# Scoring two head groups at once by 64-row tiles of TensorE into two banks, in a decoder layer kernel

**Profile.** The page is one execution under the profiler, slowest core; times in us unless marked ns, Lnnn a source line. Parts: engine busy times, 40 slices in busy tenths (PEclk is TensorE's granted clock), DMA queues, the critical chain, the costliest instruction groups (busy, mean ns, idle before and its releaser), DMA issues. The chain is left out here.

```text
span 1301.8 us, 22065 instructions
## 1 busy us (share of the span) xinstructions
PE 1113.0 (85%) x6617; PEld 726.2 (56%) x6626; DVE 1073.2 (82%) x1549; ACT 911.9 (70%) x1998; POOL 928.0 (71%) x728
## 2 busy tenths in 40 slices
PE   5666789799989998899989998999899898858785
PEld 2344565556665665566656665666566665534353
DVE  3599899879988998779878987898789977437898
ACT  4456677758886888668767876787677765646685
POOL 3699998877988798769877887788788850002265
PEclk9788899999999999999989998999899999987998
DMA  5300300041004100400022002200230213100012
GB/s 188 147 1 1 148 24 5 9 169 28 9 10 169 27 10 9 170 23 10 9 109 86 10 9 106 74 9 9 77 104 9 76 29 113 36 25 1 1 49 81
DMA packets 50371, 70.87 MB, mean 54 GB/s; under 512 B 13008, under 2 KB 41040, under 8 KB 46160
## 3 DMA queue, kind: packets, MB, share of 16 engines
q1 hardware_dynamic: 50256, 69.47, 15.5%
HBM read 56.58 MB, written 8.65 MB: 50 GB/s over the span
## 5 line engine op out<-in xcount | busy, mean ns | idle before, releaser
L652 POOL TENSOR_TENSOR u<-v,Bb 128x512 f32<-128x512 f32 x512 | 657.0, 1301 | 151.2 <-DVE he L1064 147.7
L1064 DVE TENSOR_TENSOR_SCAN he<-bank,u 128x512 f32<-128x512 f32 x512 | 610.3, 1211 | 27.3 <-ACT bank L809 8.6
L809 ACT ACTIVATE bank<-dt,A 128x508 f32<-128x508 f32 x512 | 353.8, 696 | 140.7 <-DVE he L1064 134.3
L1376 PEld LDWEIGHTS bank<-identf,he 128*128 128x128 f32 x1792 | 218.7, 146 | 75.3 <-issue 53.7
L1376 PE MATMUL bank<-identf,he 128*128 128x128 f32 x1792 | 249.4, 281 | 12.4 <-POOL he L656 7.8
L832 ACT ACTIVATE Pr<-bank,nmax 128x128 f32<-128x128 f32 x512 | 146.4, 376 | 16.2 <-DVE nmax L1098 16.2
L1434 PE MATMUL bank<-KB,x1T 128*128 128x512 f32 x256 | 144.6, 648 | 6.2 <-ACT Pr L832 4.4
L1368 PE MATMUL bank<-xg,w_dt 128*128 128x512 f32 x256 | 119.4, 610 | 11.9 <-DVE zz L1032 9.1
L1098 DVE TENSOR_REDUCE nmax<-bank 128x4 f32<-128x512 f32 x128 | 86.4, 675 | 41.2 <-PE bank L1435 40.9
L1305 PE MATMUL bank<-xT,w_in 128*128 128x512 f32 x128 | 68.3, 660 | 27.4 <-DVE Va L1053 11.7
L838 ACT COPY PT<-bank 128x512 f32<-128x512 f32 x128 | 74.9, 585 | 22.6 <-PE bank L1446 22.6
(11 more groups left out here) (158 smaller groups left out, 1733.2 us busy)
## 6 DMA issues: line engine op xcount, KB each, us to landing
Bb<-b_rows SPq DMA_DIRECT2D x32, 1024.0 KB, 6.2
KB<-kT SPq DMA_DIRECT2D x512, 8.0 KB, 1.8
xT<-in_xT SPq DMA_DIRECT2D x8, 512.0 KB, 4.1
ctxT<-in_ctxT SPq DMA_DIRECT2D x8, 512.0 KB, 3.9
xres<-in_x SPq DMA_DIRECT2D x8, 512.0 KB, 5.9
x_rows<-x SPq DMA_DIRECT2D x32, 128.0 KB, 1.7
Bb<-x_rows SPq DMA_DIRECT2D x8, 512.0 KB, 6.5
xg<-in_w SPq DMA_DIRECT2D x2, 1024.0 KB, 6.7
```

The lines of the kernel that those rows point to most:

```text
L652: nc.gpsimd.tensor_tensor(u[:, n % 4, :], v[:, c % 2, :], Bb[:, n, :], ALU.mult).then_inc(u_done, 1)
L809: nc.scalar.activation(dA[n % 2][:, :].rearrange("p (b l) -> p b l", b=B)[:, :, 1:], dt[:, c % 2, :].rearrange("p (b l) -> p b l", b=B)[:, ...
L1064: nc.vector.tensor_tensor_scan(he[:, n % 8, :], dA[n % 2][:, :], u[:, n % 4, :], 0.0, ALU.mult, ALU.add)\
L1376: ins = mm(ysum[:, b * L:b * L + L], he[:, state, b * L:b * L + L], identf[:, :], is_transpose=True, start=False, stop=last and b == B - 1)
```

**Old kernel.**

| | before |
|---|---|
| median of three runs | 1304.24 us |
| the profiled execution's own time | 1303.59 us |
| its span in the trace | 1301.8 us |
| TensorE busy, products | 1113.0 us (85%) |
| VectorE busy | 1073.2 us (82%) |
| GpSimd busy | 928.0 us (71%) |
| ScalarE busy | 911.9 us (70%) |
| mean granted clock of TensorE, share of full | 0.952 |

**Computes.**

```python
x_ssm = silu(causal_conv4(x @ W_in.T)[first half]);  res = [second half]
dt = softplus(x_ssm @ W_dt.T + b_dt)
# per state n:  h_t = exp(dt_t * A_n) * h_(t-1) + dt_t * B_t,n * x_t ;  y = sum_n h + D * x
x = layernorm(x + (y * silu(res)) @ W_out.T)
# 16 heads of 16 features, ctx gives keys and values
scores = einsum('bhqd,bhkd->bhqk', q, k) / sqrt(16)
scores = where(causal, scores, -1e9)
x = layernorm(x + softmax(scores) @ v @ w_o + b_o)
x = layernorm(x + quant_linear(relu(quant_linear(x, w1, b1)), w2, b2))
```

**Patch.** Both halves of a 128-feature block are scored together: the mask is put first into two neighbouring banks by two 128-row products, and then two products of 64 rows each, at rows 0 to 63 and 64 to 127, add the scores to the two banks. `KB` holds half as much. One maximum goes over both banks. The exponentials of a bank are turned back into the same bank. The residual and value products, which had used the former transposing bank and others, now use the two score banks and `ob`. The buffers of the silu (`zz`, `sg`) are doubled, and the steps of the silu, the attention, the sums and the fronts get new slots, with waits to fit.

```diff
-        zz = sb("zz", [P, 2, TOK])
-        sg = sb("sg", [P, 2, TOK])
+        zz = sb("zz", [P, 2, 2, TOK])
+        sg = sb("sg", [P, 2, 2, TOK])
...
-        KB = sb("KB", [P, 2, KM, HP, L])
+        KB = sb("KB", [P, 2, KM, HG, L])
...
-        sbank = bank[4]
-        pb, ob = bank[5], bank[6]
+        score = [bank[4], bank[5]]
+        both_scores = banks[:, 512 * 4:512 * 6].rearrange("p (h l) -> p h l", h=HP)
+        ob = bank[6]
...
-        SUM_AT = {0: 6, 2: 6, 3: 7, 4: 8, 5: 10, 6: 10, 7: 12, 8: 13, 10: 14, 11: 15, 12: 16, 13: 17, 14: 17, 15: 17}
+        SUM_AT = {0: 6, 2: 6, 3: 7, 4: 8, 5: 8, 6: 11, 7: 11, 8: 13, 10: 13, 11: 14, 12: 14, 13: 15, 14: 16, 15: 17}
-        FRONT_AT = (6, 19, 28, 40)
-        FRONT_PIECES = 12
-        SILU = (11, 10, 10, 10)
-        RES_AT = (2, 18, 30, 37)
-        RES_COPY = (4, 20, 32, 39)
-        RES_BANK = (ab, ab, sbank, ob)
-        V_AT = (17, 26, 33, 49)
-        V_BANK = (pb, fb, pb, pb)
+        FRONT_AT = (6, 19, 28, 42)
+        FRONT_PIECES = 6
+        SIGMOID_EXP, SIGMOID_CLIP = (19, 27, 35, 48), (21, 30, 38, 49)
+        SIGMOID_LN, SIGMOID_OUT, SILU = (23, 31, 39, 50), (26, 33, 42, 51), (28, 36, 44, 52)
+        RES_AT = ((16, 16), (23, 24), (32, 32), (39, 40))
+        RES_COPY = (18, 24, 34, 40)
+        RES_BANK = (score[0], ob, score[0], ob)
+        V_AT = (17, 33, 48, 49)
+        V_BANK = (score[1], score[1], score[0], score[1])
-        B_AT = 53
-        ATT_AT = (4, 20, 36, 52)
-        YT_AT = {5: 0, 20: 1, 22: 2, 35: 3}
+        B_AT = 55
+        ATT_AT = (5, 21, 37, 53)
+        YT_AT = {5: 0, 21: 1, 37: 2, 53: 3}
...
-        SCORES, MAXIMA, EXPS = (14, 17, 20, 23), (15, 18, 21, 24), (16, 19, 22, 25)
-        PT_FULL, PT_COPY, VALUES, OT_COPY = (18, 21, 24, 27), (19, 22, 25, 28), (20, 23, 26, 29), (21, 24, 27, 30)
+        SCORES, MAXIMA, EXPS = (14, 21), (15, 22), (16, 17, 23, 24)
+        PT_FULL, PT_COPY, VALUES, OT_COPY = (18, 19, 25, 26), (19, 20, 26, 27), (20, 21, 27, 28), (21, 22, 28, 29)
...
-                m, half = g // 2, g % 2
-                mm(sbank[:, :], qT[:, m, :], KB[:, b % 2, m, HG * half:HG * half + HG, :], start=True, stop=False)
-                mm(sbank[:, :], identb[:, :], mask[:, :].unsqueeze(1).to_broadcast([P, HG, L]), start=False, stop=True).then_inc(s_full, 1)
+            def scores(a, b, i, half_i, m, t, has_next):
+                score_banks_free(a, b, i, m, t, has_next)
+                for half in range(2):
+                    mm(score[half][:, :], identb[:, :], mask[:, :].unsqueeze(1).to_broadcast([P, HG, L]),
+                       start=True, stop=False)
...
+                for half in range(2):
+                    low, high = half * HG * DH, (half + 1) * HG * DH
+                    ins = mm(score[half][:, :], qT[low:high, m, :], KB[low:high, b % 2, m, :, :], start=False, stop=True)
+                ins.then_inc(s_full, 1)
...
+            def score_banks_free(a, b, i, m, t, has_next):
+                if m:
+                    pe.wait_ge(pt_copied, NG * i + 2)
+                    return
+                if b or not is_first(a):
+                    pe.wait_ge(pt_copied, NG * i)
+                if b < 2 and has_next:
+                    pe.wait_ge(res_copied, C * t.next().t + 2 * b + 1)
+                if b < 3 and t is not None:
+                    pe.wait_ge(v_copied, B * t.t + (1, 2, 4)[b])
...
-                    ins = nc.tensor.transpose(pb[:, h * L:h * L + L], Pr[:, g % 2, h, :], identf[:, :])
+                    ins = nc.tensor.transpose(score[g % 2][:, h * L:h * L + L], Pr[:, g % 2, h, :], identf[:, :])
...
-                    nc.vector.tensor_reduce(nmax[:, g % 2, :], sbank[:, :].rearrange("p (h l) -> p h l", h=HG),
-                                            AX.X, ALU.max, negate=True).then_inc(max_done, 1)
+                    nc.vector.tensor_reduce(nmax[:, m, :], both_scores, AX.X, ALU.max, negate=True).then_inc(max_done, 1)
```

More of the change, by code:

```diff
@@ L174, in decoder_layer @@
                           for s in range(2)] for at, n in ((288, 2), (304, 1), (312, 1)))
-        bank = [ctx.enter_context(nc.psum_tensor(f"bank{i}", [P, 512], fp32)) for i in range(8)]
+        banks = ctx.enter_context(nc.psum_tensor("banks", [P, 8 * 512], fp32))
+        bank = [banks[:, 512 * i:512 * i + 512] for i in range(8)]
         dA = [bank[0], bank[1]]
@@ L670, in step @@
                         drive(*at, first=not has_prev and at[0] is t)
[L671 to L674, removed]
+                    if has_next and p in SILU:
+                        silu(t.next(), SILU.index(p), has_prev)
                     at = dt_piece(p)
@@ new lines, in tap, with sigmoid_exp @@
+                act.wait_ge(xp_full, j + 1)
+                used = silu_before(f, chunk)
+                if used is not None:
+                    act.wait_ge(xg_done, used)
+                nc.scalar.activation(zz[:, chunk % 2, 0, :], fb[:, :], ACT.Identity, bias=cb[:, chunk:chunk + 1],
+                                     scale=cw[:, chunk, TAPS - 1:TAPS]).then_inc(x_tapped, 1)
+            def sigmoid_exp(f, chunk):
+                j = C * f.t + chunk
+                act.wait_ge(res_copied, j + 1)
+                act.wait_ge(conv_step, PAD * j + PAD)
+                nc.scalar.activation(sg[:, chunk % 2, :, :], zz[:, chunk % 2, :, :], ACT.Exp, scale=-1.0)\
+                    .then_inc(sg_exp, 1)
@@ L884, in step @@
                         for chunk, piece in front_pieces(p):
-                            front(t.next(), chunk, piece)
+                            if piece == 2:
+                                tap(t.next(), chunk)
+                        if p in SIGMOID_EXP:
+                            sigmoid_exp(t.next(), SIGMOID_EXP.index(p))
+                        if p in SIGMOID_LN:
+                            sigmoid_ln(t.next(), SIGMOID_LN.index(p))
+                        if p in SIGMOID_OUT:
+                            sigmoid_out(t.next(), SIGMOID_OUT.index(p))
                     if p - 1 in K_AT:
@@ L894, in _ @@
             for chunk, piece in first_front_pieces():
-                front(FIRST, chunk, piece)
+                if piece == 2:
+                    tap(FIRST, chunk)
                 if piece == FIRST_RES_COPY:
                     res_copy(FIRST, chunk, ab)
+                if piece == FIRST_EXP:
+                    sigmoid_exp(FIRST, chunk)
+                if piece == FIRST_LN:
+                    sigmoid_ln(FIRST, chunk)
+                if piece == FIRST_OUT:
+                    sigmoid_out(FIRST, chunk)
             b_copy(FIRST)
@@ L1137, in step @@
                         for chunk, piece in front_pieces(p):
-                            front(t.next(), chunk, piece)
+                            taps(t.next(), chunk, piece)
+                        if p in SIGMOID_CLIP:
+                            sigmoid_clip(t.next(), SIGMOID_CLIP.index(p))
                     at = dt_piece(p)
@@ L1145, in _ @@
             for chunk, piece in first_front_pieces():
[L1146 removed]
+                taps(FIRST, chunk, piece)
+                if piece == FIRST_CLIP:
+                    sigmoid_clip(FIRST, chunk)
             dve.wait_ge(consts_a, 1)
@@ L1316, in res_half, with res_bank_free @@
                     ins.then_inc(rp_full, 1)
[L1318 to L1330, removed]
+            def res_bank_free(t, chunk, has_prev, has_tail):
+                if chunk == 0:
+                    if has_tail:
+                        pe.wait_ge(pt_copied, NG * B * (t.t - 1) - 1)
+                    elif has_prev:
+                        pe.wait_ge(v_copied, B - 1)
+                if chunk == 1:
+                    if has_prev:
+                        pe.wait_ge(yt_copied, B * (t.t - 1) + 2)
+                    else:
+                        pe.wait_ge(b_copied, 1)
+                if chunk == 2:
+                    if has_prev:
+                        pe.wait_ge(pt_copied, NG * B * (t.t - 1) + 3)
+                    else:
+                        pe.wait_ge(res_copied, C * t.next().t + 1)
+                if chunk == 3:
+                    if has_prev:
+                        pe.wait_ge(yt_copied, B * (t.t - 1) + 3)
+                    else:
+                        pe.wait_ge(res_copied, C * t.next().t + 2)
             def values(t, b):
@@ L1340, in value_bank_free @@
             def value_bank_free(t, b, has_prev, has_tail):
-                if b == 0 and has_prev:
-                    pe.wait_ge(v_copied, B * t.t)
+                if b == 0:
                     if has_tail:
                         pe.wait_ge(pt_copied, NG * B * (t.t - 1))
+                    elif has_prev:
+                        pe.wait_ge(v_copied, B * t.t)
+                elif b == 2:
+                    if has_prev:
+                        pe.wait_ge(pt_copied, NG * (B * (t.t - 1) + 1) + 3)
+                    else:
+                        pe.wait_ge(res_copied, C * t.next().t + 3)
                 elif has_prev:
```

(65 more changed lines are left out.)

129 lines of the change are left out of this document (48 added, 81 removed).

**Effect.** New time over old: 1.0122, so slower.

The change made the kernel slower: 1319.18 us median of four runs (1315.67 to 1322.81) against 1303.72 us (1303.04 to 1304.31), a ratio of 1.0122 with a 95% interval of 1.0086 to 1.0159. The profiled execution took 1315.67 us and its span is 1313.9 us, 12.1 us above the span before.

What follows compares the result with a forecast made beforehand. TensorE, busy 126 to 131 of every 140 us, was taken to pace the scan stage; about two thirds of a 36 us saving on score products, 25 us, off 1304 gave 1279 us, between 1246 and 1314 us.

Steps and rivals of the forecast that it cites:

- The new order costs nothing in the likeliest case: Whole kernel: 1304 less 25 us is 1279 us, with no term added for the new banks, slots and waits.
- TensorE paces the scan stage, and relief there reaches the end: Scan stage: TensorE, busy 126 to 131 of every 140 us, sets the pace, so shorter score products shorten the kernel.
- The saving of 0.56 us for each of 64 pairs, 36 us: Score products: only two middle passes of a pair overlap, three passes of 0.56 us in place of four, 36 us less.
- The nearer 1255 us for full overlap: Score products: two groups' tiles wholly at once, 1.12 us a pair for 2.24, 72 us less, kernel nearer 1255 us.
- Two thirds of the relief reaches the end: Scan stage: about two thirds of 36 us shortens the kernel, VectorE having only some 12% idle and work staying coupled.
- The way to a slower time: Attention: chain holds both banks, TensorE stalls 0.7 us at 64 pairs without overlap, about 1350 us; half, 1326; slower has 0.25.

**Why the prediction was wrong.**

The prediction was 1279 us (1246 to 1314); the change took 1319 us. A group here is four heads, a pair is two groups, whose 64-row products the change issues together, and a pass is one of the two matmul records of a float32 product. Point by point:

- The new order costs nothing in the likeliest case: this is the step that failed. The forecast takes 25 us off for TensorE and adds nothing for the banks, slots and waits that the tiles need. With the score products put back to 128 rows, and all else as changed, the kernel took 1.0268 of the time before, 2.7% or 35 us more. The tiles gave 19 us of that back (1.0122), and 16 us of loss are left. The waits were read in inner stretches of the scan stage, where the same kernel is 1.5 us shorter than before, and the whole kernel was priced by them; in the last scan tile and after it, it is 26.5 us longer.
- TensorE paces the scan stage, and relief there reaches the end: right. With half of each score product left out in the old order (and the mask put first), TensorE had 52 us less to do and the kernel took 0.9824 of its time, 23 us less.
- The saving of 0.56 us for each of 64 pairs, 36 us: right in size, by luck. It was reasoned as three passes of 0.56 us in place of four. In fact two passes start 7 ns apart and 0.53 us later two more, and a pass over 128 rows costs 0.43 us from start to start and not 0.56, which was half of the length of two overlapping records. From the first mask product to what follows the pair, the median is 1.60 us with the tiles and 2.16 us with 128 rows in the same order: 0.56 us. The two errors cancel. The nearer 1255 us for full overlap had no such luck: the passes do run side by side, and the saving is still 36 us and not 72.
- Two thirds of the relief reaches the end: somewhat high. The tiles bought 19 of 36 us, about half; the shorter products in the old order 23 of 52.
- The way to a slower time, TensorE held in order behind the chain of scores, maximum, exponentials and transposes in both banks: the right mechanism, but not where it was expected. It does not show as a loss in the inner tiles; it shows at the ends. It had been priced only for tiles that don't overlap, and was left out of the sum.

The main cause of the outcome is the order of the attention where no front of a next tile lies beside it. In the traces the six inner scan tiles gained 13.5 us (795.8 to 782.3), while the last scan tile lost 7.6 us (110.6 to 118.2) and the attention after the last scan 12.9 us (101.2 to 114.1); the front and first tile lost 5.0 us. With the attention of the last two tiles put back into the old slots and banks, and all else as changed, the ratio fell from 1.0122 to 1.0033, 12 us (10 us by the medians). In another pair of kernels, both with the old slots of the sums, the same step gave 1344.3 to 1334.1 us, 10 us. Most of this lies after the last scan (114.1 to 106.6 us), little in the last scan tile (118.2 to 116.4).

TensorE's waits after the last scan rose from 17.6 to 32.0 us with the change and fell to 14.6 us with the old order at the ends. They are not one wait, and not all of the loss. Moving the copy of the outputs ahead of the exponentials took 9.7 us from the largest and gave no time that could be told. Splitting the pairs into single groups inside the new order gave none either. And with only the last tile's attention in the old order the waits were 18.1 us, but the stretch still took 110.9 us.

Part of the loss goes with TensorE's clock: 0.86 of full against 0.95 before, about 32 us at 1.2 GHz against 10 us. It was 0.86 as well in the run just named, and 0.90 where the old order at both ends left the stretch 5.4 us longer than before. The order costs time at full clock too: the fourth drained sequence took 17.8 us before, 20.3 us with the change and 18.4 us with the old order at the ends, all but free of the low clock. What brings the clock down was not isolated. Longer gaps of TensorE fit the change's trace, but not the run with waits of 18.1 us and a clock of 0.86.

Open remain the 5 us of the front and first tile, in which there is no attention (a run whose code there is the same was 2.7 us shorter, 160.8 against 163.5 us, so part may be chance), and some 6 us of the last tile, which kept 116.4 us with its attention in the old order. Open is also where all of the 35 us of the new order lie: the order of the attention at the ends explains 10 to 12 of them. The slots of the sums are not the reason: put back, they made the whole 1.6% slower. The slots of the fronts, values and silu, the doubled silu buffers, and the passage from the new order to the old inside a kernel were not tried alone. The tiles were not tried in pairs in the old order, which has one bank for scores.

**What to carry to other kernels.**

Price a change of order at the ends of a software pipeline, not only in its steady part: a chain that is hidden between other work stands bare in the last rounds, and six sequences there lost what twenty-four had gained. Before a new order is built around a saving on the pacing engine, measure the two apart: the saving alone in the old order, if only by leaving work out, and the new order without the saving, here 35 us dearer than the old. And take the cost of a matmul from the distance of two starts, up to the start of what follows, not from the length of its record.

**What the runs showed of the hardware.**

Two float32 products on the upper and lower 64 rows, into two banks, run side by side: four passes of 512 columns in 1.13 us, in two twos whose starts lie 7 ns apart. They were issued one group after the other; that the first two are both groups' first passes is inferred, for the records don't name their rows. Two such passes take 0.52 to 0.53 us to the next start, one pass over 128 rows 0.43 us, and the first of them starts 0.31 us after the mask product ahead, against 0.22 us. So the tiles saved 0.56 us for a pair and not the 0.86 us of two passes. The mean granted clock differs between executions of one kernel, and the time with it: the changed kernel's spans were 1313.9 us at 0.952, 1317.1 and 1317.7 us at 0.947, and 1321.0 us at 0.945. So two kernels 5 us apart can't be told by one profile each.
